# Cross-attention and FFN, float32: TensorE's side jobs cut into single products, probability products issued in pairs of groups

## The edit

The jobs are cut to pieces of one term or one block (12 for k and for q, 8 for `wo`, v and `z`, 16 for w21), and a table per job says in which unit each piece is issued, up to four in one. The `pv` groups are issued two at a time, in every eighth unit, and the probabilities get four buffers for two. The copies, statistics and inversions on ScalarE, VectorE and GpSimd, and the order of SyncE's queue, move with them; the pairing of even and odd heads reads a copy in SBUF for the PSUM bank, and `pv` waits for that copy alone. In the lead the merging of the first w21 is gone (it moves into turn 0, with its two copies on ScalarE), and two products per block that nobody reads (`keep_warm`) take its place.

```diff
-XT_UNITS = (1, 2)
-K_UNITS = (5, 6, 8, 9)
-Q_UNITS = (12, 13, 15, 16)
-WO_UNITS = (20, 21, 23, 24)
-V_UNITS = (28, 29, 31, 32)
-YT_UNITS = (36, 37)
-Z_UNITS = (40, 41, 43, 44)
-B2_UNIT = 50
-W21_UNITS = ({50: (0,), 51: (1,), 52: (2,), 53: (3, 4), 54: (5,), 55: (6,), 56: (7,)},
-             {57: (0, 1), 58: (2,), 59: (3,), 60: (4,), 61: (5, 6), 62: (7,)})
+XT_AT = (0, 0)
+K_AT = (4, 4, 4, 4, 6, 6, 7, 7, 8, 9, 9, 9)
+Q_AT = (11, 12, 12, 13, 13, 13, 14, 15, 15, 16, 17, 17)
+WO_AT = (20, 20, 21, 22, 24, 24, 25, 25)
+V_AT = (28, 28, 29, 30, 31, 31, 32, 32)
+YT_AT = (34, 34)
+Z_AT = (36, 36, 37, 37, 39, 39, 40, 40)
+W21_AT = (45, 46, 47, 48, 49, 50, 52, 52, 54, 55, 56, 56, 59, 60, 61, 62)
+B2_UNIT = 44
+
+EVEN_AT = (23, 50)
+MASK_AT = (25, 58)
+ODD_AT = (36, 2)
+PAIR_AT = (38, 9)
+INVERT_AT = (55, 7)
+Y_NORM_AT = (32, 32)
+CTX_AT = 42
+X_STATS_AT = (33, 35)
+X_AGGREGATE_AT = 45
+X_NORM_AT = (49, 56)
...
-        probs = [sb(f"probs{i}", [P, 4, S]) for i in range(2)]
+        probs = [sb(f"probs{i}", [P, 4, S]) for i in range(4)]
...
             def turn(b, post, prep, load):
                 if post:
                     gather_sums(b - 1, 1)
-                store_max(b, 1)
-                if post:
-                    stack_quad(b, 3)
                 if load:
                     wait_apart(sp, norm_ready[0], 4 * (b + 2))
                     load_x(b + 2)
+                store_max(b, 1)
                 if post:
                     save_inverse(b - 1, 1)
+                    stack_quad(b, 3)
                     spread_inverse(b - 1, 1)
                     wait_apart(sp, w21_done, 2 * b)
                     wait_apart(sp, b2_part_ready, b)
                     load_ffn(b)
                 store_max(b, 2)
-                if prep:
-                    stack_quad(b + 1, 0)
                 if load:
                     wait_apart(sp, ctx_ready, b + 2)
                     load_ctx(b + 2)
                 if prep:
+                    stack_quad(b + 1, 0)
                     stack_quad(b + 1, 1)
-                gather_sums(b, 0)
                 store_max(b, 3, prep)
-                save_inverse(b, 0)
-                spread_inverse(b, 0)
                 if post:
                     store_out(b - 1, 0)
                     store_out(b - 1, 1)
                 if prep:
                     stack_quad(b + 1, 2)
-                load_y(b)
+                gather_sums(b, 0)
                 if prep:
                     store_max(b + 1, 0)
...
+                load_y(b)
+                save_inverse(b, 0)
+                spread_inverse(b, 0)
...
+            def keep_warm(n):
+
+                for t in range(2):
+                    rows = slice(HALF * t, HALF * t + HALF)
+                    mm(misc[t][:, :], w_hi[rows, WK, 0, 0:P], w_hi[rows, WQ].rearrange("p f d -> p (f d)"),
+                       start=True, stop=True)
...
-                        wait(pe, odd_out, pair)
+                        wait(pe, odd_copied, pair)
                 wait(pe, exp_done, UNITS * b + 4 * n + 4)
                 for j in range(4):
                     last = mm(pv_bank[32 * j:32 * j + 32, :], vs[:, kc, 4 * g + j, :],
-                              probs[n % 2][:, j, :], start=(kc == 0), stop=(kc == 3),
+                              probs[n % 4][:, j, :], start=(kc == 0), stop=(kc == 3),
...
+            def qk_piece(job, which, i):
+
+                phase, f, n = i // 6, i % 6 // 3, i % 3
                 src, w = ((normedT_hi, normedT_lo), WQ) if which == 0 else ((ctx_hi, ctx_lo), WK)
-                for n, (i, j) in enumerate(TERMS):
+                left, right = TERMS[n]
+                for t in order(phase):
+                    m, rows = t ^ phase, TILES[t]
+                    last = mm(misc[m][:, :], (w_hi, w_lo)[left][rows, w, f, m * P:(m + 1) * P], src[right][rows, f, :],
+                              start=(i == 0), stop=(i == 11))
+                    if i % 6 == 5:
+                        last.then_inc(qk_done if phase else half_done[job], 1)
+
+            def rows_piece(job, lefts, rights, i, done):
+
+                phase, s, f = i // 4, i % 4 // 2, i % 2
+                top = 2 * len(lefts) - 2
+                for n, (left, right) in enumerate(TERMS[:top + 1]):
                     for t in order(phase):
-                        m, rows = t ^ phase, TILES[t]
-                        last = mm(misc[m][:, :], (w_hi, w_lo)[i][rows, w, f, m * P:(m + 1) * P], src[j][rows, f, :],
-                                  start=(phase == 0 and f == 0 and n == 0), stop=(phase == 1 and f == F - 1 and n == 2))
-                        if f == F - 1 and n == 2:
-                            last.then_inc(qk_done if phase else half_done["qk"[which]], 1)
-
-            def rows_step(job, lefts, rights, phase, s, done):
-
-                top = 2 * len(lefts) - 2
-                for f in range(F):
-                    for n, (i, j) in enumerate(TERMS[:top + 1]):
-                        for t in order(phase):
-                            half, rows = t ^ phase, TILES[t]
-                            c = 2 * half + s
-                            last = mm(misc[half][:, s * D:(s + 1) * D], lefts[i][rows, f, c * P:(c + 1) * P],
-                                      rights[j](rows, f), start=(phase == 0 and s == 0 and f == 0 and n == 0),
-                                      stop=(phase == 1 and s == 1 and f == F - 1 and n == top), skip_group_check=True)
-                            if s == 1 and f == F - 1 and n == top:
-                                last.then_inc(done if phase else half_done[job], 1)
+                        half, rows = t ^ phase, TILES[t]
+                        c = 2 * half + s
+                        last = mm(misc[half][:, s * D:(s + 1) * D], lefts[left][rows, f, c * P:(c + 1) * P],
+                                  rights[right](rows, f), start=(i == 0 and n == 0), stop=(i == 7 and n == top),
+                                  skip_group_check=True)
+                        if i % 4 == 3 and n == top:
+                            last.then_inc(done if phase else half_done[job], 1)
...
+            def w21_piece(i, b2):
+
+                phase, o = i // OC, i % OC
                 for t in order(phase):
                     f, rows = t ^ phase, TILES[t]
                     last = mm(misc[f][:, 0:D], w1_in[rows, o, f * P:(f + 1) * P], w2_in[rows, o, :],
-                              start=(phase == 0 and o == 0 and not (b2 and f == 0)),
-                              stop=(phase == 1 and o == OC - 1), skip_group_check=True)
+                              start=(i == 0 and not (b2 and f == 0)), stop=(i == 2 * OC - 1), skip_group_check=True)
                     if o == OC - 1:
                         last.then_inc(w21_done if phase else half_done["w21"], 1)
...
+                    for i in pieces(K_AT, u):
+                        if i == 0:
+                            wait(pe, xT_out, 2 * b + 2)
+                            wait(pe, ctx_ready, b + 2)
+                        if i == 6:
+                            crossed("k", 2 * b + 2, 1)
+                        qk_piece("k", 1, i)
...
+                if prep and u == B2_UNIT:
+                    wait(pe, out_ready, 2 * b if post else 0)
+                    wait(pe, v_ready, 2 * b + 4)
+                    b2sum(b)
+                for i in pieces(W21_AT, u):
+                    if i == 0:
+                        wait(pe, out_ready, 2 * b if post else 0)
+                        wait(pe, ffn_loaded, 64 * (b + 1))
+                    if i == OC:
+                        crossed("w21", 2 * b + 2, 1)
+                    w21_piece(i, prep)
...
-                    if u % 4 == 2:
-                        if prep and u == B2_UNIT:
-                            wait(pe, out_ready, 2 * b if post else 0)
-                            wait(pe, v_ready, 2 * b + 4)
-                            b2sum(b)
-                        if u > 4:
-                            pv(b, u // 4 - 1)
-                        elif post:
-                            pv(b - 1, 15)
+                    if u % 8 == 2:
+                        for n in (u // 4 - 2, u // 4 - 1):
+                            if u > 8:
+                                pv(b, n)
+                            elif post:
+                                pv(b - 1, 16 + n)
+                    if u == UNITS - 2 and not prep:
+                        pv(b, 14)
...
-                if n == 0:
-                    pe.wait_ge(ffn_loaded, 64)
-                if n < F * OC:
-                    w21_part(n, n // OC)
+                if n > 1:
+                    keep_warm(n)
...
-                    wait(act, pv_done, 16 * b + kc - 1)
-                act.activation(probs[kc % 2][:, j, :], st_of(u, prep)[:, :], ACT.Exp).then_inc(exp_done, 1)
+                    wait(act, pv_done, 16 * b + kc - 3)
+                act.activation(probs[kc % 4][:, j, :], st_of(u, prep)[:, :], ACT.Exp).then_inc(exp_done, 1)
```

(194 more changed lines are left out.)

1 line of the change is left out of this document (removed).

## The program it belongs to

```
x  = x + attention(layernorm(x), ctx, ctx)        # q, k, v, softmax, Wo, with biases
x  = x + (layernorm(x) @ W1.T + b1) @ W2.T + b2   # one W1, W2 (inner size 1024) per sequence, no activation between
```

## Where the time went without the edit

| | |
|---|---|
| time, median of 3 | 637.8 us (634.3 to 641.44) |
| profiled execution, its own time | 641.85 us |
| span of its profile | 640.1 us |
| TensorE products busy | 582.1 us (91%) |
| VectorE busy | 444.4 us (69%) |
| ScalarE busy | 374.7 us (59%) |
| GpSimd busy | 279.7 us (44%) |
| mean granted TensorE clock | 0.936 |
| chain that ended last | TensorE 61%, VectorE 10%, issue 8%, ScalarE 7%, DMA 6%, SyncE's queue 5% |

### Its profile

One profiled execution on the slowest core, in us unless ns is written; L12 is line 12 of the kernel. 1 busy time (PEld: TensorE's weight loads), 2 busy tenths in 40 slices (PEclk: granted clock), 3 DMA queues, 4 the chain that ended last, 5 costly groups with the idle time before them and its releaser, 6 DMA issues.

```text
span 640.1 us, 13217 instructions
## 1 busy us (share of the span) xinstructions
PE 582.1 (91%) x4179; PEld 334.2 (52%) x4179; DVE 444.4 (69%) x809; ACT 374.7 (59%) x692; POOL 279.7 (44%) x367
## 2 busy tenths in 40 slices
PE   7799988889998899898998899998998999898988
PEld 7544542345554555555555555555554555343567
DVE  6536787778767598686866688586867797667114
ACT  4102675866666476764756675765766666656730
POOL 4002428443933448244762539244752556103701
PEclk9855897999889899998989999999989999988999
DMA  8702052165232554045240654046241534060200
GB/s 281 199 15 50 34 129 61 47 186 162 72 83 49 187 134 134 2 133 182 57 126 13 219 133 112 22 108 207 66 118 31 191 82 134 2 200 2 86 1 33
DMA packets 34080, 65.29 MB, mean 102 GB/s; under 512 B 9778, under 2 KB 11642, under 8 KB 31994
## 3 DMA queue, kind: packets, MB, share of 16 engines
q1 hardware_dynamic: 34042, 64.81, 34.8%
HBM read 34.65 MB, written 4.44 MB: 61 GB/s over the span
## 4 chain that ended last, share of the span: by engine, by line
PE 61%; DVE 10%; issue 8%; ACT 7%; DMA 6%; SPq 5%; POOL 2%; DVEq 0%; ACTq 0%; POOLq 0%
PE pv L495 15%; PE st L481 10%; PE misc L570 9%; PE misc L615 9%; PE nat L464 8%; DVE neg_max L946 5%; ACT probs L792 3%; SPq L338 3%; PE misc L606 3%; DMA inv_sum<-inv_dram 2%; DVE stats L957 2%; DMA inv_dram<-inv_small 1%; DVE y L1027 1%; ACT odd_sum L840 1%; POOL attnT L1208 1%
## 5 line engine op out<-in xcount | busy, mean ns | idle before, releaser
L946 DVE TENSOR_REDUCE neg_max<-nat 128x1 f32<-128x512 f32 x512 | 336.9, 684 | 121.9 <-PE nat L464 120.2
L792 ACT ACTIVATE probs<-st 128x512 f32<-128x512 f32 x505 | 288.0, 599 | 176.3 <-PE st L481 169.5
L464 PE MATMUL nat<-ks,qs 63*128 63x512 f32 x512 | 249.7, 519 | 14.6 <-DVE neg_max L946 12.7
L481 PE MATMUL st<-qs,ks 64*128 64x512 f32 x505 | 236.7, 501 | 24.1 <-ACT probs L792 23.4
L481 PEld LDWEIGHTS st<-qs,ks 64*128 64x128 f32 x505 | 93.4, 192 | 134.5 <-ACT probs L792 116.5
L495 PE MATMUL pv<-probs,vs 128*32 128x512 f32 x1024 | 143.2, 632 | 1.1 <-ACT probs L792 1.1
L464 PEld LDWEIGHTS nat<-ks,qs 63*128 63x128 f32 x512 | 97.4, 196 | 44.1 <-DVE neg_max L946 36.7
L615 PE MATMUL misc<-w_in 64*128 64x256 f32 x448 | 68.6, 399 | 0.0
L615 PEld LDWEIGHTS misc<-w_in 64*128 64x128 f32 x448 | 42.7, 191 | 32.1 <-issue 27.2
L1199 POOL COPY vs<-v_nat 128x256 f32<-128x256 f32 x32 | 12.1, 398 | 101.1 <-PE pv L495 77.2
L570 PE MATMUL misc<-wo_in,attnT 64*128 64x256 f32 x224 | 32.2, 405 | 9.3 <-POOL attnT L1208 9.3
(11 more groups left out here) (161 smaller groups left out, 759.9 us busy)
## 6 DMA issues: line engine op xcount, KB each, us to landing
w_in<-w SPq DMA_DIRECT2D x8, 1024.0 KB
w_in<-w2T SPq DMA_DIRECT2D x8, 1024.0 KB
ks<-hi SPq DMA_DIRECT2D x64, 128.0 KB, 2.4
qs<-hi SPq DMA_DIRECT2D x64, 128.0 KB, 2.4
x_in<-x SPq DMA_DIRECT2D x8, 512.0 KB, 3.4
ctx_in<-ctxT SPq DMA_DIRECT2D x8, 512.0 KB, 3.7
ks<-lo SPq DMA_DIRECT2D x32, 128.0 KB, 2.4
qs<-lo SPq DMA_DIRECT2D x32, 128.0 KB, 2.4
```

The costliest lines, as they stand in the source:

```text
L464: mm(ring(at)[:, :], qs[rows, 2 * g + jj, c * P:(c + 1) * P], ks[rows, 2 * g + jj, :], start=True, stop=True).then_inc(nat_done, 1)
L481: mm(st_of(u, prep)[:, :], ks[rows, 2 * g + jj, kc * P:(kc + 1) * P], qs[rows, 2 * g + jj, :], start=True, stop=True).then_inc(st_done, 1)
L792: act.activation(probs[kc % 2][:, j, :], st_of(u, prep)[:, :], ACT.Exp).then_inc(exp_done, 1)
L946: dve.tensor_reduce(neg_max[:, g % 2, col:col + 1], ring(at_nat(n))[:, :], AX.X, ALU.max, negate=True).then_inc(max_done, 1)
```

## Measured

New time over old: 0.962, so faster.

The changed kernel takes 613.5 us (609.7 to 615.6) against 636.8 us: a ratio of 0.962, interval 0.954 to 0.969. It is faster, by about 23 us, inside the range and close to the point that was forecast, but only in part by the account that was given for it. The two profiled executions lie further apart (641.85 and 609.66 us) than the medians, so what follows from the traces is somewhat too large against the 23 us.

What follows compares the result with a forecast made beforehand. TensorE's instruction stream was taken to set the pace, not by product throughput alone. 637.8 - 10 (lead) - 18 (switches) - 9 (attnT wait) - 7 (filling) + 10 (given back) = 604, rounded up to 608 us; range 592 to 628 in 8 of 10 cases.

Steps and rivals of the forecast that it cites:

- The lead: Before turn 0: two short products replace the w21 product, steps fall from 1.87 us to 1.15 or 0.7; net about -10 us.
- The switches: Probability groups in the turns: eight fewer switches per turn at about 0.3 us each, 2.3 us a turn, 18 us in all.
- The wait for attnT: TensorE's 2.16 us wait ahead of wo should go, as the inversion starts earlier: 1.5 us a turn, 9 in all.
- The filling of units: Single pieces fill units bound by VectorE's 0.69 us, for perhaps 1 us a turn more; 7 us in the sum.
- What is given back: Double groups block TensorE 2 us, outlasting ScalarE's two st banks, VectorE has little slack: 1 to 1.5 us a turn, about 10.
- tighter tables: Waits between the more tightly placed jobs: the sum of 604 us was rounded up to 608 us for them.
- The rival that the forecast named: Helpers' pace after 2 us blocks plus tight-job waits lose 3 us a turn beyond switch gains, near 648 us; slower: 0.07.

## Review

### Why the time was right and half of the reasons were not

The cause of the 23 us: taking the first w21 product out of the lead gave about 15 us (with the old lead put back the kernel took 628.5 us for 613.5), and issuing the probability groups in pairs gave some 30 us in the turns (with single groups it took 643.6 us). Against them stand two helpers that the change moved behind other work. With SyncE's gathering of the softmax sums alone put back ahead of the copying of keys and queries, the kernel took 594.9 us, 19 less. With part of GpSimd's products for the bias b2 left out as well, it took 562.2 us, 51 less in all; the last 33 us are not the price of the order alone, since that run does less work. The parts do not add up to 23, because each run measures its part in the presence of the others.

- **The lead.** Forecast: a step, from one score block for VectorE to the next, falls from 1.87 us to between 0.7 and 1.15, 11 to 17 us, less 3 to 4 for the w21 work in turn 0, 10 us net. Mechanism right, size too small: a step fell to 0.60 to 0.69 us, VectorE's own pace, and unit 6 of turn 0 came 19.0 us sooner in the profiles (68.3 to 49.3 us). Turn 0 did not grow (60.6 us before, 60.9 after, from unit 6 to unit 6), and 15 us net were measured. The forecast made VectorE's pace hang on the warm products keeping the clock up; without them, at a granted clock of 0.70, the lead was still paced by VectorE (0.6 us a block), and the kernel took 616.6 us, hardly more.
- **The switches.** Forecast: eight switches fewer a turn at 0.3 us each, 2.3 us a turn, 18 in all. Direction right. The rows say a little more per pair: beyond the ordinary distances of 0.24 us between pairs, two single groups cost 2 x (0.42 + 1.00 + 0.34) - 4 x 0.24 = 2.56 us, a double one 0.42 + 1.86 + 0.33 - 2 x 0.24 = 2.13; 0.43 us saved, an estimated 3.4 a turn. With single groups put back a steady turn took 4.2 us more, about 2 of them in waits, largely for y and its norm, and the rest in switches and a little clock. The Trainium skill ("TensorEngine Tiling (Array Packing)", Key Properties) says that changing the tiling mode, and not just the tile, drains TensorE; the trace agrees in that a switch costs time, with 0.42 us into the 128x32 products and 0.34 out of them against 0.24 between 64-row products.
- **The wait for attnT.** Forecast: gone, 1.5 us a turn. It fell from 8.8 to 3.7 us over five steady turns, 1 us a turn, not gone. The forecast's 9 us in all are also only six turns' worth at 1.5.
- **The filling of units.** Forecast: about 1 us a turn from single pieces. With k, q, wo and v bunched again as before the kernel took 615.2 us: 2 us in all, within the measurement's uncertainty. For these four jobs this step missed; z and w21 were not tried.
- **What is given back.** Forecast: the 2 us double groups starve ScalarE and VectorE, 1 to 1.5 us a turn, 10 in all, and 4 us for tighter tables. This is the step that failed. The loss was not starvation behind the double groups: ScalarE's idle time ahead of its exponentials, over five steady turns, fell from 115.0 to 84.1 us, and was 112.0 with single groups put back. What was given back came from the order of the helpers, which the diff shows and the prediction read only for its gain. On GpSimd, 11 us of products for the bias b2 (`b2_parts`) now stand ahead of the addition of b2 to y. On SyncE's queue, the gathering of the sums stands behind a copying that waits for unit 47, three units ahead of ScalarE's need of the sums. TensorE stops 1.9 us for the one and 1.8 to 3.6 for the other in each steady turn. In one of these turns the granted clock was 0.63 and 0.57 in windows of 3.5 and 4 us behind the stops; in another it stayed at 1.00 behind both. Units 38 to 54 therefore grew from 17.7 to 21.5 us while the rest of the turn shrank by 6.2. Moving the gathering alone back to its old place made it 594.9 us.
- **What the forecast did not have.** The kernel before had as much waiting in its steady turns as the changed one: 28.7 us over five turns against 30.0. It was short waits for ScalarE (12.7 us, 20 times) and VectorE (7.2 us, 24 times), and 8.8 us for attnT. Most of these went with the change, and the two long stops, 4.3 us a turn, took their place. The short waits for ScalarE stayed away with single groups put back (5 waits, not 20), so the pairing is not what removed them; whether the four probability buffers or the new places of the helpers did was not tried.

In the profiles a steady turn gained 2.4 us (72.5 to 70.2), about what the forecast had for it (20 us over eight turns, 2.5 each), but as the difference of 6.2 us won and 3.8 lost. Over the whole kernel the runs leave only 8 to 10 us for everything but the lead (23 less 15; 638.0 less 628.5), half of the 20, and the lead gave 15 for 10: the sum came out near because these two misses have opposite signs, which is luck. The rival that the forecast named, waits between tightly placed jobs and helpers' pace at 3 us a turn beyond the gain of the switches, pointed at the right kind of loss but laid it to the jobs' tables and the double groups. The gathering of the sums alone cost 3.9 us a turn in the profiles (70.2 to 66.3); with part of GpSimd's work left out too a turn took 62.3. Either was outweighed by what the rest gained.

On the clock, the Trainium skill ("TensorE: Matmul & The Clock Gate", Part 1) says that the throttled state is the default and that activity releases it. The trace agrees in this: both stretches at the lower clock in the turn looked at (0.63 and 0.57) stand behind an idle TensorE, and with the stops gone the granted clock was 1.00 over five turns. It does not show that such a stop always lowers the clock, since it did not in the turn before.

What stays open: how much of the last 33 us comes from the addition to y being late and how much from GpSimd having less to do, since that run cut work. A reordering alone was not tried; TensorE's sum of the `b2_parts` at unit 44 (`b2sum`) might then have to wait. Open too are the spread of z and w21 and the cause of the short waits' going.

### What to carry to other kernels

When a change moves helpers together with the main engine's work, read each moved helper for what now stands ahead of it in its own queue: an in-order queue passes on the wait of whatever it is placed behind, and here one such placement alone cost 19 us, where the whole change gained 23. Cut the span at the same landmarks before and after, since a turn shorter by 2.4 us hid 6.2 us won and 3.8 lost. And a stop of TensorE can cost more than its length, here an estimated 2 us a turn at the lower clock beside 4.3 us of waiting.

### What was not expected of the hardware

Stops as short as 1.9 and 2.2 us were followed by 3.5 and 4 us at a granted clock of 0.63 and 0.57, most of it at the lower of the two levels (1.2 GHz); with them gone, TensorE did the same 2,614 products in 302.2 us of busy time for 318.9. A stop of this length is not always followed by a fall: in one of the changed kernel's five steady turns the granted clock stayed at 1.00 behind both, and in the kernel with the gathering of the sums moved back, the 3.1 us behind one stop of 1.91 us had a granted clock of 1.00, and 4 us behind another of 1.92 us had 0.50. And before the change TensorE was listed busy for 54.2 of the 60.3 us from 8 to 68.3 us, in and just behind the lead, and yet granted only 0.63.
